# Last stage: another order of GpSimd's and VectorE's work, and loops over one tile

## What was changed

In `body` of VectorE, `add_up` and `norm_x` come before `best`. In `body` of GpSimd, `blocks` comes before `root_q`, `sums` after `root_x`, and `root_n` before `numbers`. SyncE, TensorE and VectorE loop over one tile, GpSimd and ScalarE over two as before. Each gate of VectorE (a memset of one column) has its own column.

```diff
-        def iterations(body):
-            return [*range(HEAD, LOOP)], [*range(LAST, TILES + 2)]
-
         def skewed(eng, body):
-            before, behind = iterations(body)
-            for i in before:
+            for i in range(HEAD, LOOP):
+                body(i)
+            with eng.Fori(LOOP, LAST) as i:
+                body(i)
+            for i in range(LAST, TILES + 2):
+                body(i)
+
+        def skewed_pairs(eng, body):
+            for i in range(HEAD, LOOP):
                 body(i, i % 2)
             with eng.Fori(LOOP // 2, LAST // 2) as g:
                 for k in range(2):
                     body(2 * g + k, k)
...
                     if has(i, -1):
                         experts(i - 1)
                         weights(i - 1)
-                    if has(i, 1):
-                        root_q(i + 1)
-                    if has(i, 0):
-                        sums(i)
                     if has(i, -2):
                         blocks(i - 2, k)
+                    if has(i, 1):
+                        root_q(i + 1)
                     if has(i, 2):
                         root_x(i + 2)
                     if has(i, 0):
+                        sums(i)
+                    if has(i, 1):
+                        root_n(i + 1)
+                    if has(i, 0):
                         numbers(i)
-                    if has(i, 1):
-                        root_n(i + 1)
...
-                skewed(pool, body)
+                skewed_pairs(pool, body)
...
-                skewed(a, body)
+                skewed_pairs(a, body)
...
-                def gate(st):
-                    st.mark(nc.vector.memset(gates[:, 1:2], 0.0))
+                def gate(st, column):
+                    st.mark(nc.vector.memset(gates[:, column:column + 1], 0.0))
...
-                def body(i, k):
-                    if has(i, 0):
-                        best(i)
+                def body(i):
                     if has(i, -2):
                         add_up(i - 2)
                     if has(i, 2):
                         norm_x(i + 2)
+                    if has(i, 0):
+                        best(i)
                     if has(i, -1):
                         hots(i - 1)
                     if has(i, -2):
```

More of the change, by code:

```diff
@@ L1260, in peer @@
         act = sb("act", [P, 2, HI, P]); wE = sb("wE", [P, TG, HI]); gblk = sb("gblk", [P, HI, P]); o = sb("o", [P, D])
-        gates = sb("gates", [P, 2]); eps = sb("eps", [P, 1]); one = sb("one", [P, 1]); c15 = sb("c15", [P, R]); mhalf = sb("mhalf", [P, 1]); gate_q = sb("gate_q", [P, 1])
+        gates = sb("gates", [P, 9]); eps = sb("eps", [P, 1]); one = sb("one", [P, 1]); c15 = sb("c15", [P, R]); mhalf = sb("mhalf", [P, 1]); gate_q = sb("gate_q", [P, 1])
         ps = ctx.enter_context(nc.psum_tensor("pr_ps", [P, 8, 512], F32))
@@ L1283, in skewed @@
                     body(2 * g + k, k)
-            for i in behind:
+            for i in range(LAST, TILES + 2):
                 body(i, i % 2)
@@ L1424, in body @@
                         weights(i - 1)
+                    if has(i, -2):
+                        blocks(i - 2, k)
                     if has(i, 1):
                         root_q(i + 1)
-                    if has(i, 0):
-                        sums(i)
-                    if has(i, -2):
-                        blocks(i - 2, k)
                     if has(i, 2):
@@ L1433, in body @@
                     if has(i, 0):
-                        numbers(i)
+                        sums(i)
                     if has(i, 1):
                         root_n(i + 1)
+                    if has(i, 0):
+                        numbers(i)
                 nc.gpsimd.memset(c15[:, :], 1.5)
@@ L1712, in best @@
                     after(v, S["sif_ready"], t)
-                    gate(st)
+                    gate(st, 1)
                     for r in range(R):
@@ L1716, in best @@
                     st.link(last)
-                    gate(st)
+                    gate(st, 2)
                     for r in range(R):
@@ L1723, in best @@
                     v.wait_ge(S["s_taken"], t + 1)
-                    gate(st)
+                    gate(st, 3)
                     for r in range(R):
@@ L1728, in best @@
                     v.wait_ge(S["sv_ready"], t + 1)
-                    gate(st)
+                    gate(st, 4)
                     for r in range(R):
@@ L1737, in rank @@
                     v.wait_ge(S["cand_ready"], t + 1)
-                    gate(st)
+                    gate(st, 5)
                     for h in range(H):
@@ L1741, in rank @@
                     st.link(last)
-                    gate(st)
+                    gate(st, 6)
                     for h in range(H):
@@ L1745, in rank @@
                     st.link(last)
-                    gate(st)
+                    gate(st, 7)
                     for h in range(H):
@@ L1751, in rank @@
                     after(v, S["fi_masked"], t)
-                    gate(st)
+                    gate(st, 8)
                     for h in range(H):
```

## What the kernel has to compute

```python
s0 = jnp.einsum('bshq,eq->bshe', _l2norm(q0), _l2norm(keys0))
s1 = jnp.einsum('bshq,eq->bshe', _l2norm(q1), _l2norm(keys1))
sc0, ix0 = jax.lax.top_k(s0, K)                       # K = 16 of 64
sc1, ix1 = jax.lax.top_k(s1, K)
cs = (sc0[..., :, None] + sc1[..., None, :]).reshape(b, s, H, K * K)
ci = (ix0[..., :, None] + ix1[..., None, :]).reshape(b, s, H, K * K)
fs, pos = jax.lax.top_k(cs, K)
fi = jnp.take_along_axis(ci, pos, axis=-1)
w = jax.nn.softmax(fs, axis=-1)
inner = jnp.einsum('bsd,bshkd->bshk', hidden_states, expert_down[fi])
act = jax.nn.gelu(inner, approximate=False)
out = jnp.einsum('bshk,bshko->bso', act * w, expert_up[fi])
return h + out
```

## Where the time went without the edit

| | |
|---|---|
| time, median of 3 runs | 3764.28 us (3760.68 to 3765.39) |
| the profiled execution | 3758.02 us, its span 3756.2 us |
| busy over the span | DVE 74%, PE 62%, POOL 43%, ACT 40% |
| chain of waits that ended last | DVE 48% of the span, "issue" 6% |
| DVE idle from 1800 to 3700 us, before L1688 | 47.7 us in 17 gaps ("issue") |
| the same, before L1715 | 38.6 us in 41 gaps ("issue"), the longest 3.0 us |
| DVE idle before the first max of three successive tiles | 0.17, 2.77 and 0.17 us |
| DVE idle in the loop of 30 turns at L1085 (an earlier stage, some eight instructions a turn) | 42.5 us before L1092, waiting for PE; none by "issue" |
| from `apply_x` to `apply_x` of the next tile but one, 2982.88 to 3045.58 us | 62.70 us |

### One profiled run, no edit

How to read it: one execution, slowest core, us unless ns; L and a number is a source line. 1 busy time by engine, 2 the same in 40 slices (tenths; PEclk the granted TensorE clock), 3 DMA queues, 4 the chain that set the end, 5 groups by cost and what they waited for, 6 DMA issues and landing times.

```text
span 3756.2 us, 87186 instructions
## 1 busy us (share of the span) xinstructions
PE 2321.1 (62%) x25233; PEld 1754.2 (47%) x25233; DVE 2784.5 (74%) x18305; ACT 1498.1 (40%) x4473; POOL 1619.3 (43%) x4292
## 2 busy tenths in 40 slices
PE   9995776677664555435555555555555555555554
PEld 3444665567654433323444444444444444444443
DVE  0005998571111778767999999999999999999997
ACT  0002332231111444335555555555555555555553
POOL 0002333233785444534444444444444444444443
PEclk9997777896887665655555555555555555555555
DMA  8661222311332001010000000000000000000000
GB/s 330 276 268 48 67 70 63 74 60 45 72 73 45 28 26 30 26 34 5 8 7 7 7 7 7 7 7 7 7 7 7 7 7 7 7 7 7 7 7 8
DMA packets 164271, 167.93 MB, mean 45 GB/s; under 512 B 42981, under 2 KB 148759, under 8 KB 159961
## 3 DMA queue, kind: packets, MB, share of 16 engines
q1 hardware_dynamic: 146745, 147.99, 11.9%
q0 software_dynamic: 17312, 17.92, 2.5%
HBM read 130.64 MB, written 35.18 MB: 44 GB/s over the span
## 4 chain that ended last, share of the span: by engine, by line
DVE 48%; issue 6%; PE 1%; ACT 0%; DVEq 0%; POOL 0%; DMA 0%; SPq 0%; POOLq 0%; ACTq 0%
DVE pr_oh_lo L1776 8%; DVE pr_si L1719 5%; DVE pr_si L1731 5%; DVE pr_sw L1721 5%; DVE pr_sv L1715 4%; DVE pr_sv L1726 4%; DVE pr_cw L1754 3%; DVE pr_cw L1744 3%; DVE pr_oh_hi L1774 2%; DVE pr_cm L1748 2%; DVE pr_w_hi L1780 2%; DVE pr_cm L1740 2%; DVE pr_wraw L1760 1%; DVE pr_wsum L1762 1%; DVE pr_w L1778 1%
## 5 line engine op out<-in xcount | busy, mean ns | idle before, releaser
L1508 PE MATMUL pr_ps<-pr_w_hi,pr_oh_lo 128*32 128x8 f16 x16640 | 269.4, 205 | 296.1 <-DVE pr_o L1793 279.0
L1508 PEld LDWEIGHTS pr_ps<-pr_w_hi,pr_oh_lo 128*32 128x32 f16 x16640 | 264.7, 158 | 312.8 <-DVE pr_w_hi L1780 300.0
L1776 DVE TENSOR_SCALAR pr_oh_lo<-pr_lo 128x256 f16<-128x256 uint16 x1560 | 304.1, 271 | 0.0
L1477 PE MATMUL pr_ps<-pr_kblk,pr_qT 128*128 128x256 f32 x520 | 243.2, 648 | 56.4 <-ACT pr_qT L1583 56.4
L143 PE MATMUL em_ps<-em_x,em_w 128*128 128x512 f32 x576 | 252.4, 597 | 8.8 <-DMA em_x<-in_x_main 8.8
L1469 PE MATMUL pr_ps<-pr_ident,pr_q 128*128 128x128 f32 x260 | 72.4, 433 | 295.2 <-ACT pr_q L1577 295.2
L1477 PEld LDWEIGHTS pr_ps<-pr_kblk,pr_qT 128*128 128x128 f32 x520 | 163.6, 330 | 117.7 <-ACT pr_qT L1583 82.5
L1619 ACT ACTIVATE pr_apart<-pr_lo,pr_minus 128x256 f16<-128x256 uint16 x520 | 214.1, 498 | 2.2 <-DVE pr_lo L1771 0.4
L1524 PE MATMUL pr_ps<-pr_up,pr_gblk 128*128 128x128 f32 x520 | 122.4, 409 | 147.7 <-POOL pr_gblk L1416 147.7
L174 DVE SCALAR_TENSOR_TENSOR em_tokT<-em_ps,em_bias,em_pos 128x512 f32<-128x512 f32 x16 | 12.0, 751 | 259.4 <-PE em_ps L132 251.8
L1731 DVE FIND_INDEX8 pr_si<-pr_sv,pr_sw 128x8 uint32<-128x64 f32 x1040 | 203.3, 218 | 0.0
(11 more groups left out here) (326 smaller groups left out, 7376.6 us busy)
## 6 DMA issues: line engine op xcount, KB each, us to landing
em_x<-in_x_main SPq DMA_DIRECT2D x16, 2560.0 KB, 13.5
em_x<-in_x_main SPq DMA_DIRECT2D x16, 1536.0 KB, 7.2
mx_w_e<-in_w_ffn SPq DMA_DIRECT2D x16, 578.0 KB, 4.1
a_x<-h SPq DMA_DIRECT2D x64, 130.0 KB
a_xr<-h SPq DMA_DIRECT2D x64, 130.0 KB
h<-a_h SPq DMA_DIRECT2D x64, 130.0 KB
em_x<-in_x_main SPq DMA_DIRECT2D x16, 512.0 KB, 4.0
h<-em_tok POOLq DMA_DIRECT2D x16, 260.0 KB, 10.0
```

What stands on the lines that cost most here:

```text
L1477: last = nc.tensor.matmul(ps_s[:, j // 2, (j % 2) * 256:(j % 2 + 1) * 256], qT[:, j, :], kblk[:, :], start=True, stop=True)
L1508: last = nc.tensor.matmul(ps_w[g * 32:(g + 1) * 32, u * HI * SPLIT:(u + 1) * HI * SPLIT], oh_lo[:, :, c], w_hi[:, :, :, c].rearrange("p a ...
L1776: last = nc.vector.tensor_scalar(oh_lo[:, e, :], lo[:, :], float(e), None, ALU.is_equal)
```

## Timing with the edit

Faster: a run takes 2.9% less time than it did.

| kernel | time, median | ratio to before (95% interval) |
|---|---|---|
| before, run beside it | 3762.68 us (3760.68 to 3765.39) | |
| changed | 3655.40 us (3652.31 to 3657.95) | 0.9714 (0.9697 to 0.9731) |

The changed kernel is 107.3 us faster. The prediction was 3670 us, with a range of 3640 to 3712 us. The profiled execution has a span of 3656.3 us.

What follows compares the result with a forecast made beforehand. VectorE was taken to set the last stage's pace; a tile changes by -2.4 - 1.4 + 2.0 = -1.8 us, -1.6 with loss allowed, so 61 tiles give -98 us: 3666 us. Predicted 3670 us, range 3640 to 3712.

Steps and rivals of the forecast that it cites:

- One-hots: VectorE's 28 one-hots a tile, without GpSimd's blocks and numbers beside them: 0.12 us each, 3.4 us, saving 2.4 us a tile.
- Little is given back beside the searches: GpSimd's moved work falls beside VectorE's max, max_index and match_replace, which keep the same pace; little given back.
- The loop's turn goes with half the body: VectorE's loop turn, 2.8 us for two tiles, mostly goes with half the body: 1.4 us a tile saved; two chances in three.
- The wait for x: VectorE's norm_x, now close behind apply_x, which frees x's only buffer, waits for the load: about 2.0 us a tile added.
- loss allowed: Allowance on the last stage's sum for a tile: -1.8 us taken as -1.6 us.
- The rival of 3825 us: Each one-tile turn costs 2.8 us and x's delayed load is paid too: +1.0 us a tile; slower given 0.10.

## Review

### Why the prediction was right, and what it mis-sized

**Main cause.** VectorE sets the pace of the last stage: in 61 tiles before it was idle for 86 us, all of it behind `apply_x`, and most of that at the loop's turn. GpSimd's work slowed its one-hot instructions (28 compares of 128x256 a tile, 4 high and 24 low) while both ran. With nothing but GpSimd's order of before put back into the changed kernel, it took 3790.3 us instead of 3655.4 us: this part is worth 135 us, about 2.1 us on each tile, and more than the whole gain of 107 us. The loops over one tile are worth 76.5 us by themselves (3765.2 to 3688.7 us with them alone). A new wait for x, of 1.38 us a tile, took much of the two gains back: with the statistics of x behind the search again the kernel took 3559.1 us, 96.3 us less than the changed kernel.

**One-hots: right in cause, a little too large.** The forecast was that they run at 0.12 us each without GpSimd's work beside them, 2.4 us a tile saved. VectorE's stretch from the low key numbers (`lo`) to the residual's sum, which holds the one-hots, went from 8.02 to 5.98 us, 2.04 us. Where it came from, by the starts in the two timelines: 1.36 us in the 24 low one-hots (4.60 to 3.24 us), 0.52 us in the four high ones, and 0.18 us in `lo` and `hi`. The free pace is 3.24/24 = 0.135 us. The 0.12 of the forecast came from dividing a stretch of 1.10 us by nine instructions, of which some lay only partly in it. The changed kernel shows nine to a stretch of 1.00 us in the same view, at a pace of 0.135:

```profile
3000.20:3001.20 1.00, 1.00 (x9) 0.50 0.00 0
```

The trace before had this pace too. Cut into stretches of 0.02 us, it shows eight low one-hots that start between 3000.14 and 3001.08 us, while GpSimd does only one-column work: 0.134 us apart. Beside `numbers`, the candidate numbers, eleven start between 3001.22 and 3003.60 us: 0.238 us apart. There the starts lie at the ends of GpSimd's instructions: those end at 3001.57, 3002.06, 3002.38 and 3002.69 us, and one-hots start at 3001.56, 3002.06, 3002.38 and 3002.68 us. So the one-hots stood until the GpSimd instruction beside them had ended. With GpSimd's order of before put back into the changed kernel it is the same: GpSimd's instructions end at 3025.55, 3025.87 and 3026.19 us, and one-hots start at 3025.56, 3025.86 and 3026.18 us.

The Trainium skill (GPSIMD Engine Reference, section Key points) says that GpSimd shares its SBUF interfaces with VectorE, and that VectorE's instructions in a two-port mode, or with two SBUF inputs, contend with it. The traces agree in the contention, for the one-hots, which have one input of 16 bits (4.67 us for 24 beside GpSimd's work, 3.34 us without). No run here shows the mode of an instruction or which port was busy.

**Little is given back beside the searches: right.** The forecast was that max, `max_index` and `match_replace` keep their pace beside the moved work. `blocks`, the products for the output, moved beside the first search: its max has a mean of 210 ns before and 211 ns after, its `max_index` 218 and 219 ns, its `match_replace` 206 and 209 ns. `numbers` moved beside the ranking of the sums: its `match_replace` took 197 and 197 ns, its second max 199 and 200 ns, its last `match_replace` 196 and 198 ns.

**The loop's turn goes with half the body: right.** The forecast was, at two chances in three, that the turn of VectorE's loop costs 2.8 us because its body is two tiles long, and that most of it goes with half the length. With one-tile loops as the only change a turn cost 0.24 us; with VectorE's loop alone back on two tiles in the changed kernel it cost 2.73 us again. The instruction queue's packets moved with it, 34 with one tile in VectorE's loop and 181 with two, so the long turn goes together with fetching VectorE's instructions again. Two lengths of the body were run and none between. Per tile, (2.77 + 0.17)/2 = 1.47 us became 0.20 us, 1.27 us saved where 1.4 was forecast.

The Trainium skill (Runtime: NRT & Kernel Launch, section Instruction fetch mechanics) says that a taken branch to code outside the short window held on chip has to fetch it before going on. The traces agree in this: the idle time and the packets come and go together. What size of body is just too long, no run here shows.

**The wait for x: right in cause, too large.** Since the statistics of x now stand right behind the last reader of its only buffer, a wait for the load was forecast, at 2.0 us a tile, and measured at 1.38 us. This is the term that was mis-sized most. Two numbers make the difference: the load landed in 1.8 us, not in 2.2, and VectorE came 0.20 us later, held by its short turn. Its place is the cause: moving the statistics behind the search removed it and 96.3 us with it, of which 61 x 1.38 = 84 us are the wait itself.

**The sum.** By the measured terms a tile changes by -2.04 - 1.27 + 1.38 us, and by +0.16 us for the statistics in their new place (with them behind the search a tile is 1.54 us shorter, 0.16 us more than the wait): -1.77 us. The timelines give 31.35 us before and 29.61 us after, -1.74 us; 61 tiles make -106 us, and -107.3 us was measured. The forecast was -2.4 - 1.4 + 2.0 = -1.8 us, and -1.6 us with 0.2 us of loss allowed. The loss came, at 0.16 us. That the sum lies so near was in part luck: the one-hots' gain (0.36 us too much), the turn's (0.13 us too much) and the wait for x (0.62 us too much) were all too large, and the last stood against the first two. Between -1.6 and -1.77 us lie 0.17 us a tile, 10 us in 61 tiles; the other 4 of the 15 us between 3670 and 3655 us were rounding, since the sum gave 3666 us.

**The rival of 3825 us**, that each one-tile turn costs 2.8 us and the load is paid in full as well, did not come: a one-tile turn cost 0.20 us, and with VectorE's long turn restored the turn hid the load's wait in the tile behind it.

### What to carry to other kernels

When one engine is busy all the time, compare the pace of the same instructions beside and away from GpSimd's work; here some 30% of the low one-hots' time was the neighbour's, and only the order of work had to change. A loop on that engine should be looked at by the idle time behind its turn and by the packets of the instruction queue; where both are large, a shorter body is worth a try, as here, though it makes more turns. An order that brings the first reader of a single buffer right behind the last reader of the load before puts the load on the path: the wait of 1.38 us a tile was found by the load's time to landing, not by its name in the profile.

### What the runs showed of the hardware that was not expected

- Beside `numbers` the next one-hot of VectorE starts when a GpSimd instruction ends. In the kernel before ten one-hots start from 3001.56 to 3003.60 us, and nine of these starts lie within 0.02 us of such an end. VectorE did not run slower all along there; it stood still and went on.
- The loads of x landed faster when VectorE's instructions were not fetched again: 2.2 us before and 2.1 us with VectorE over two tiles (181 packets), 1.8 us in all four kernels with 34 packets, in either order of work. That the fetches delay the loads was not tested by itself.
- Not all of GpSimd's work beside the one-hots costs time. `root_x`, on one column, ran beside them from 2985.55 to 2986.4 us in the kernel with x behind the search, and the one-hots there took 0.63 and 3.34 us, as without it. The kernel before shows the same: beside its one-column work the low one-hots kept their 0.134 us.
- The gains do not add up: the one-tile loops alone gain 76.5 us, and the new order with VectorE's loop left at two tiles gains 64.8 us. That is 141 us, yet together they gain 107 to 110 us (against 3762.7 and 3765.2 us for the kernel before). The long turn hid the wait for x in half of the tiles, and shortening it laid that wait bare: two tiles lost 2.46 us of idle time by the short turns in the old order, and 1.57 us in the new one, which in 30 pairs is 27 of the 31 to 34 us that are missing.
